# A quarter of the head tiles get their low half from GpSimd, out of an unrounded copy in SBUF

## The chip, the cores and the metric

The kernel runs on one core of one Trainium2 chip. The metric is device microseconds (us) of one execution, the median of the executions timed; lower is better.

## What is computed

Sixteen graphs of 512 nodes with 256 features each go through four layers: a gated graph layer (here "0"), two masked attention layers ("1a", "1b") with one head of width 128, one masked attention layer ("2") with one head of width 256, and one masked attention layer ("3") with 8 heads of width 32. Each ends in a layer norm. Cut to the part that the change touches, layer 3 is:

```python
q = (x @ Wq + bq).reshape(b, n, H, HD)          # H = 8, HD = 32
k = (x @ Wk + bk).reshape(b, n, H, HD)
v = (x @ Wv + bv).reshape(b, n, H, HD)
scores = jnp.einsum('bnhd,bmhd->bhnm', q, k) * scale
scores = jnp.where(mask, -inf, scores)          # mask: adj == 0
attn = jax.nn.softmax(scores, axis=-1)
h = jnp.einsum('bhnm,bmhd->bnhd', attn, v).reshape(b, n, d)
y = h @ Wo + bo + x                             # then layer norm
```

## The kernel before

**Precision by halves.** Every float32 operand of a matrix product is split in two: ScalarE copies it to a rounded "high" tile (fp32r), and another engine subtracts high from the original to leave a "low" tile. A product is then made as high x low, low x high and high x high; in layer 3 the two halves of the transposed probabilities are each multiplied with `v3`, which holds both halves of v side by side.

**A tile.** A tile is 128 rows of one head's 512 x 512 score matrix, so a head has four (`it` = 0 to 3), a batch has 32 in its heads and 12 in layers 1a, 1b and 2. Over 16 batches that is 512 head tiles and 192 others. Each passes through these steps; the lines are those of the profile:

- `S` on PE: scores into one of two banks `scores_bank` (L1300).
- `S` on DVE: mask, and row minimum of the negated scores, into `probs`, a ring of four (L1218).
- `S` on ACT: exponential in place with the row sum (L1008).
- `T` on PE: four 128 x 128 transposes into one of two banks `transposed_bank` (L1306).
- `T` on ACT: `probsT_high` from the bank (L1016). From the second head on it waits for the product `ov` of the head before, which read the same columns of `probsT_high`.
- `T` on DVE: `probsT_low` = bank minus `probsT_high` (L1225). Its signal `pt_lo` frees the bank for PE and releases the products.

In the heads, two tiles (`it` 0 and 1, or 2 and 3) feed one product `ov` on PE (8 matmuls of 256 columns, L1300), which ACT copies out (`pair_T`, L1026). Every two heads PE turns the result (`ht`), and DVE scales it into `heads_nodes` (L1252, L1254). After the heads come `hx`, `y` and the layer norm `norm`, then on GpSimd the `affine` step (L946 and L948: multiply by gamma, add beta, 128 x 1024 each) and the store.

**The order.** Nothing is scheduled at run time. `parts_of(b)` lists the steps of batch b, each with its engine, an assumed duration and its needs. `schedule()` is a greedy planner: it walks an assumed clock and, of all steps whose needs have an end, takes the one that can start first on its engine, ties by the length of work behind it and the hand-set `FRONT_FIRST` and `HEADS_FIRST`. The result `ORDER` is a fixed in-order list for each of the five queues. Two batches are in flight (`SLOTS` = 2), so a front (layers 0 to 2) of one lies among the heads of the other where the planner found it so. Steps `S` and `T` have lanes of their own next to the `main` lane of a batch. Where the planner sees PE idle for over `GAP`, `keep_busy` issues matmuls whose result nobody reads (L1351), into a bank that is free. `POOL_PORT` and `DVE_PORT` name steps of GpSimd and DVE that the planner does not let start over one another (only the DVE step is moved).

**GpSimd before.** It makes `xT_low` of layer 0 (L931), a difference of the gates (`gate_r`, L936), all affine steps, and issues the loads of `labels_T` (L919) and `mask_bias` (L926). It reads SBUF only in all of them.

Of the kernel before, what the change touches and what calls it, by code (L numbers as in the profile page):

```python
# [78 lines left out]
GAP, SHARE = 0.6, 0.65  # L79
POOL_PORT = {"affine", "z", "xT"}  # L80
DVE_PORT = {"x", "more", "wd", "in", "z", "ht"}

def parts_of(b):
# [76 lines left out]
    def tiles(units, us):  # L160

        ts = [(u, it) for u in units for it in range(NT)]
        lag = 3
        for n in range(len(ts) + lag):
            if n < len(ts):
                add("PE", ("S",) + ts[n], us, ("SP", ("stack",) + ts[n][0]) if ts[n][0][0] == "3" else None,
                    ("PE", ("ht", b - 1, 3)) if b and n == NT else None)
                add("DVE", ("S",) + ts[n], 0.61, ("PE", ("S",) + ts[n]))
            if lag <= n < len(ts) + lag:
                u, it = t = ts[n - lag]  # L170
                add("PE", ("T",) + t, TURN, ("ACT", ("S",) + t),
                    ("PE", ("ov", b, u[2] - 1, it // 2)) if u[0] == "3" and u[2] else None)
                add("ACT", ("T",) + t, 0.48, ("PE", ("T",) + t),
                    ("PE", ("ov", b, u[2] - 1, it // 2)) if u[0] == "3" and u[2] else None)
                add("DVE", ("T",) + t, 0.6, ("ACT", ("T",) + t))
            if n < len(ts):
                add("ACT", ("S",) + ts[n], 0.72, ("DVE", ("S",) + ts[n]))
            m = n - lag
            if m >= 0 and m % 2 == 1 and units[0][0] == "3":
                u, half = units[m // NT], m % NT // 2  # L180
                h = u[2]
                add("PE", ("ov", b, h, half), 1.03, ("DVE", ("T", u, 2 * half + 1)),
                    ("PE", ("ht", b - 1, 3)) if b and h == 0 else None)
                add("ACT", ("ov", b, h, half), 0.28, ("PE", ("ov", b, h, half)),
                    ("PE", ("ht", b, h // 2 - 1)) if h > 1 else ("PE", ("ht", b - 1, 3)) if b else None)
                if half and h % 2:
                    p = h // 2
                    add("PE", ("ht", b, p), TURN, ("ACT", ("ov", b, h, 1)), ("PE", ("hx", b - 1, 1)) if b and p == 0 else None)
                    add("ACT", ("ht", b, p), 0.28, ("PE", ("ht", b, p)), ("DVE", ("ht", b, p - 1)) if p else
                        ("DVE", ("ht", b - 1, 3)) if b else None)  # L190
                    add("DVE", ("ht", b, p), 1.03, ("ACT", ("ht", b, p)),
                        ("PE", ("hx", b, 0)) if p == 2 else ("PE", ("hx", b - 1, 1)) if b and not p else None)
                    if p % 2:
                        add("PE", ("hx", b, p // 2), TURN, ("DVE", ("ht", b, p)))
                        split("hx", b, p // 2)

    for layer in LAYERS:
# [14 lines left out]
        for ip in range(2):  # L212
            add("PE", ("pv", layer, b, ip), 24 * MM_HALF, ("DVE", ("T", (layer, b, 0), NT - 1)), ("DVE", ("v", layer, b, 1)))
            add("DVE", ("pv", layer, b, ip), 1.5 if ip else 1.95, ("PE", ("pv", layer, b, ip)), ("Pool", ("affine", BEFORE[layer], b)))
# [53 lines left out]
def schedule(fill):  # L268
# [35 lines left out]
    at = dict.fromkeys(todo, 0)  # L304
    groups, scores, turned, taken, meeting, port = [], [], [], 0, None, []
    for _ in range(len(parts)):
        best = None
        for k, lane in todo.items():
# [7 lines left out]
            if e == "PE":  # L316
                if meeting is not None and step != ("wd", meeting, 1):
                    continue
                if step[0] not in ("S", "T") and groups and opens(groups[-1]) not in (None, b):
                    continue  # L320

                if step[0] == "S":
                    needs += [("DVE", p) for p in scores[-2:-1]]
                elif step[0] == "T":
                    needs += [("DVE", p) for p in turned[-2:-1]]
                elif len(groups) >= GBANKS:
                    needs += reader(groups[-GBANKS])
            if e == "DVE" and step[0] == "S":

# [14 lines left out]
        if e == "PE" and start - free[e] > GAP:  # L344

            free_from = []
            for kind, users, deep in (("S", scores, 2), ("T", turned, 2), ("G", groups, GBANKS)):
                if len(users) < deep:
                    continue
                last = reader(users[-deep]) if kind == "G" else [("DVE", users[-deep])]  # L350
                if all(p in end for p in last):
# [11 lines left out]
        if e == "PE":  # L363
            (scores if step[0] == "S" else turned if step[0] == "T" else groups).append(step)
        taken += e == "DVE" and step[0] == "S"
        if step[0] == "labels":
            meeting = step[1]
# [52 lines left out]
def build(nc, x, xT, adj, adjT, wraw, wfold, wgen, bcols, rep, rep_bo, out):  # L420
    ctx = ExitStack()
    with ctx:
# [26 lines left out]

        probs = new("probs", [P, RING, N], F32)  # L450


# [317 lines left out]
        s_taken = signal("s_taken", steps("DVE", "S"))  # L770
        pt_lo = signal("pt_lo", steps("DVE", "T"))
        y_done = signal("y_done", steps("DVE", "pv", "y"))
        scaled = signal("scaled", steps("DVE", "norm"))
# [92 lines left out]
        def turned(k):  # L866
            return psT[:, t_ready.at(k) % 2, :]

        def shift_col(k):
            c = slot(k[1][1]) * NT + k[2]  # L870
            return slice(c, c + 1)

        with nc.Block() as block:
# [37 lines left out]
            def _(pool):  # L911
                for k in ORDER["Pool"]:
# [19 lines left out]
                    elif kind == "z":  # L932
                        _, b, et = k
                        s = slot(b)
                        pool.wait_ge(act_gru.sem, act_gru.at(("in", b, et)))
                        nc.gpsimd.tensor_sub(tA[s][:, et, :], xTf[s][:, et, :], tB[s][:, et, :]).then_inc(pool_d.sem, 1)  # L936
                    elif kind == "affine":
                        _, layer, b = k
# [12 lines left out]
            def _(act):  # L951
                for k in ORDER["ACT"]:
# [57 lines left out]
                    elif kind == "T":  # L1010
                        _, u, it = k
                        act.wait_ge(t_ready.sem, t_ready.at(k))
                        if u[2]:

                            act.wait_ge(g_ready.sem, g_ready.at(("ov", u[1], u[2] - 1, it // 2)))
                        nc.scalar.copy(pth[slot(u[1])][:, :, it * P:(it + 1) * P],  # L1016
                                       turned(k).rearrange("p (j i) -> p j i", j=NT)).then_inc(pt_hi.sem, 1)
                    elif kind == "ov":
# [248 lines left out]
            def _(pe):  # L1267
# [71 lines left out]
                def keep_busy(bank, n, count):  # L1339
# [4 lines left out]
                    elif bank == "T":  # L1344
                        pe.wait_ge(pt_lo.sem, pt_lo.at(steps("PE", "T")[n - 2]))
                        to = psT[:, (n + 1) % 2, :]
# [6 lines left out]
                for k in ORDER["PE"]:  # L1353
# [101 lines left out]
                    elif kind == "T":  # L1455
                        n = t_ready.at(k)
                        pe.wait_ge(p_ready.sem, p_ready.at(("S",) + k[1:]))
                        if n > 2:

                            pe.wait_ge(pt_lo.sem, pt_lo.at(steps("PE", "T")[n - 3]))  # L1460
                        turn(turned(k), [ring(k)[:, jt * P:(jt + 1) * P] for jt in range(NT)]).then_inc(t_ready.sem, 1)
                    elif kind == "pv":
                        _, layer, b, ip = k
                        s = slot(b)
                        if ip == 0:
                            pe.wait_ge(lo.sem, lo.at(("v", layer, b, 1)))
                            pe.wait_ge(pt_lo.sem, pt_lo.at(("T", (layer, b, 0), NT - 1)))
                        for j in range(2):
# [5 lines left out]
                    elif kind == "ov":  # L1474
                        _, b, h, half = k
                        i_ = slice(half * D, (half + 1) * D)
                        pe.wait_ge(lo.sem, lo.at(("v", "3", b, 1)))
                        pe.wait_ge(pt_lo.sem, pt_lo.at(("T", ("3", b, h), 2 * half + 1)))
                        t = []
# [74 lines left out]
```

## Time and profile before

| | |
|---|---|
| median of 3 runs | 2677.7 us |
| lowest and highest | 2666.39 and 2683.73 us |
| profiled execution | 2678.83 us |
| its span | 2676.9 us |
| mean granted TensorE clock | 0.979 of full |
| PE busy | 2463.3 us, 92% |
| DVE busy | 2063.0 us, 77% |
| ACT busy | 1540.2 us, 58% |
| GpSimd busy | 499.5 us, 19% |

The span is the time from the first to the last instruction of the profiled execution. An engine's busy time is the sum of its instructions' durations. On ACT and DVE the next instruction begins before the last one's duration is over, so the distance from one start to the next is shorter than the duration shown.

### The profile page before, as it was taken

Reading aid. Unit: us, or ns where it says so; the run is one execution under the profiler, and the core shown is the slowest. Engines: PE = TensorE matmul, PEld = TensorE weight load, DVE = VectorE, ACT = ScalarE, POOL = GpSimd, SP = SyncE. Lnnn points to the kernel's source line nnn. Section 1 sums busy time; section 2 is a strip of 40 time slices with the busy share of each in tenths; the row PEclk is TensorE's granted clock in tenths of the full one; section 3 lists DMA queues with packets and bytes.
Section 4 is the critical chain, followed back from the end, with each engine's and each line's share of the span. In section 5 each row is a group of like instructions: output and inputs, shape, how many; then the busy total and the mean of one; then the engine's idle time right before and its main releaser. Section 6 shows DMA issues by size and latency. Waiting matters only on the chain.

```text
span 2676.9 us, 44142 instructions
## 1 busy us (share of the span) xinstructions
PE 2463.3 (92%) x15172; PEld 2097.4 (78%) x15172; DVE 2063.0 (77%) x5413; ACT 1540.2 (58%) x3347; POOL 499.5 (19%) x255
## 2 busy tenths in 40 slices
PE   5999999998999989999899998999999999999997
PEld 3888777877788877888778887788877888778875
DVE  5677977788778887778777787777877878778886
ACT  3456764476544764448654486545774457734675
POOL 1221122111222111221121201222012210123101
PEclk7999999999999999999999999999999999999999
DMA  5001320013100221002310022100211013110111
GB/s 173 1 1 36 74 58 9 1 48 74 46 9 1 56 69 43 9 4 53 79 40 1 13 47 77 41 1 20 70 49 39 1 30 71 44 33 1 30 46 36
DMA packets 76103, 102.70 MB, mean 38 GB/s; under 512 B 13792, under 2 KB 46560, under 8 KB 75488
## 3 DMA queue, kind: packets, MB, share of 16 engines
q1 hardware_dynamic: 58976, 82.91, 11.0%
q0 software_dynamic: 16896, 16.78, 4.2%
q8 instruction: 137, 2.24, 0.4%
q14 instruction: 94, 0.77, 0.1%
HBM read 57.69 MB, written 8.39 MB: 25 GB/s over the span
## 4 chain that ended last, share of the span: by engine, by line
PE 57%; DVE 29%; issue 6%; ACT 4%; DMA 2%; SPq 1%; POOL 0%; POOLq 0%; DVEq 0%; ACTq 0%
PE group_bank L1300 36%; PE scores_bank L1300 8%; PE transposed_bank L1306 8%; DVE probsT_low L1225 4%; DVE probs L1218 4%; DVE ln_stats L1054 3%; DVE x_nodes L1060 2%; PE group_bank L1411 2%; DVE one_over_count L1130 2%; DVE q_low L1206 1%; PE group_bank L1381 1%; DVE ln_newton L1086 1%; DVE x_nodes L1093 1%; PE group_bank L1306 1%; DVE xT_low L1204 1%
## 5 line engine op out<-in xcount | busy, mean ns | idle before, releaser
L1008 ACT ACTIVATE probs<-probs,negated_row_max 128x512 f32<-128x512 f32 x704 | 509.5, 725 | 174.0 <-DVE negated_row_max L1218 172.6
L1218 DVE CUSTOM_DVE_ANT_0 probs<-scores_bank,mask_bias 128x512 f32<-128x512 f32 x704 | 469.3, 684 | 113.1 <-PE scores_bank L1300 68.2
L1225 DVE TENSOR_TENSOR probsT_low<-transposed_bank,probsT_high 128x512 fp32r<-128x512 f32 x704 | 469.2, 684 | 53.3 <-ACT probsT_high L1016 51.4
L1016 ACT CAST probsT_high<-transposed_bank 128x512 fp32r<-128x512 f32 x704 | 396.2, 585 | 117.1 <-PE transposed_bank L1306 111.8
L1306 PE MATMUL transposed_bank<-identity,probs 128*128 128x128 f32 x2816 | 406.2, 275 | 29.0 <-DVE probsT_low L1225 20.2
L1306 PEld LDWEIGHTS transposed_bank<-identity,probs 128*128 128x128 f32 x2816 | 321.8, 141 | 105.5 <-issue 42.2
L946 POOL TENSOR_TENSOR x_nodes<-x_nodes,rows_replicated 128x1024 f32<-128x1024 f32 x80 | 191.6, 2395 | 1058.5 <-PE group_bank L1411 776.3
L1300 PE MATMUL group_bank<-probsT_low,v 128*128 128x256 f32 x1024 | 278.1, 304 | 7.0 <-DVE take_more L1135 3.7
L1300 PE MATMUL group_bank<-probsT_high,v 128*128 128x256 f32 x1024 | 257.4, 284 | 0.0
L1300 PE MATMUL scores_bank<-stack_k,stack_q 96*128 96x512 f32 x512 | 202.4, 449 | 28.2 <-DMA stack_k<-q_high 12.9
L1300 PE MATMUL group_bank<-v_low,probsT_high 128*128 128x256 f32 x768 | 218.8, 285 | 6.7 <-DVE probsT_low L1225 6.7
L1300 PE MATMUL group_bank<-v_high,probsT_high 128*128 128x256 f32 x768 | 217.2, 283 | 0.0
L1300 PE MATMUL group_bank<-v_high,probsT_low 128*128 128x256 f32 x768 | 217.2, 283 | 0.0
L1300 PE MATMUL group_bank<-xT_low,weights_high 128*128 128x512 f32 x512 | 208.0, 406 | 7.4 <-DVE xT_low L1204 6.9
L1300 PEld LDWEIGHTS group_bank<-probsT_low,v 128*128 128x128 f32 x1024 | 196.3, 192 | 13.9 <-DVE take_more L1135 6.5
L1300 PE MATMUL group_bank<-xT_high,weights_low 128*128 128x512 f32 x512 | 202.2, 395 | 0.0
L1300 PE MATMUL group_bank<-xT_high,weights_high 128*128 128x512 f32 x512 | 201.5, 394 | 0.0
L1300 PEld LDWEIGHTS group_bank<-probsT_high,v 128*128 128x128 f32 x1024 | 197.2, 193 | 0.3
L948 POOL TENSOR_TENSOR x_nodes<-x_nodes,rows_replicated 128x1024 f32<-128x1024 f32 x80 | 195.2, 2440 | 6.3
L1002 ACT ACTIVATE q_high<-group_bank,bias_columns 128x512 fp32r<-128x512 f32 x160 | 109.0, 686 | 129.0 <-PE group_bank L1300 116.3
L1206 DVE SCALAR_TENSOR_TENSOR q_low<-group_bank,bias_columns,q_high 128x512 fp32r<-128x512 f32 x160 | 118.4, 747 | 62.6 <-ACT q_high L1002 62.1
L1300 PEld LDWEIGHTS group_bank<-v_low,probsT_high 128*128 128x128 f32 x768 | 146.7, 191 | 12.3 <-issue 9.9
(180 smaller groups left out, 5542.7 us busy)
## 6 DMA issues: line engine op xcount, KB each, us to landing
x_unsplit<-in_x SPq DMA_DIRECT2D x16, 512.0 KB, 4.1
x_features<-in_xT SPq DMA_DIRECT2D x16, 512.0 KB, 4.9
labels_T<-in_adjT POOLq DMA_DIRECT2D x16, 512.0 KB, 5.8
mask_bias<-in_adj POOLq DMA_DIRECT2D x16, 512.0 KB, 6.0
stack_q<-q_high SPq DMA_DIRECT2D x128, 64.0 KB, 2.0
stack_k<-q_high SPq DMA_DIRECT2D x128, 64.0 KB, 2.0
stack_q<-xT_high SPq DMA_DIRECT2D x128, 64.0 KB, 2.0
stack_k<-xT_high SPq DMA_DIRECT2D x128, 64.0 KB, 2.0
```

The lines of the kernel that those rows point to most:

```text
L946: nc.gpsimd.tensor_mul(xi[s][:], xi[s][:], g).then_inc(affine.sem, 1)
L948: nc.gpsimd.tensor_add(xi[s][:], xi[s][:], beta).then_inc(affine.sem, 1)
L1002: a = nc.scalar.activation(high, gbank(k), ACT.Identity, bias=col)
L1008: nc.scalar.activation(ring(k), ring(k), ACT.Exp, bias=nmax[:, shift_col(k)], scale=-1.0, accum_out=rsum[:, slot(u[1]), u[2], it:it + 1]). ...
L1016: nc.scalar.copy(pth[slot(u[1])][:, :, it * P:(it + 1) * P], turned(k).rearrange("p (j i) -> p j i", j=NT)).then_inc(pt_hi.sem, 1)
L1054: mark(nc.vector.bn_stats(stats[:, s, it, :], src))
L1060: a = nc.vector.scalar_tensor_tensor(out=xi[s][:, it, :], in0=gbank(k)[:, j * D:(j + 1) * D], scalar=scale[:, it:it + 1], in1=xi[s][:, it, :],
L1206: a = nc.vector.scalar_tensor_tensor(out=low, in0=src, scalar=col, in1=f32(high), op0=ALU.add, op1=ALU.subtract)
L1218: nc.vector.tensor_tensor_reduce(out=ring(k), in0=psS[:, n % 2, :], in1=mbias[slot(b)][:, it, :], scale=1.0, scalar=HIGHEST, op0=ALU.add, ...
L1225: nc.vector.tensor_sub(ptl[slot(u[1])][:, :, o], turned(k).rearrange("p (j i) -> p j i", j=NT), f32(pth[slot(u[1])][:, :, o])).then_inc(pt ...
L1300: mm = nc.tensor.matmul(ps, a, b, start=(n == 0), stop=(n == len(terms) - 1))
L1306: mm = nc.tensor.transpose(ps[:, n * P:(n + 1) * P], src, ident[:])
```

## The change

For tile `it` = 1 of each head of layer 3 (128 tiles: 16 batches x 8 heads), `T` is made in another way. ACT copies the bank twice: to `probsT_high` as before, and unrounded to a new SBUF buffer `turned_unsplit` (two slots of 128 x 512 float32). GpSimd then subtracts `probsT_high` from that copy into `probsT_low`. DVE does nothing for these tiles. The bank is now freed by the second copy of ACT, where DVE's subtraction freed it; the second copy waits until GpSimd has read the copy two pool tiles earlier. Products wait for the signal of each tile that they read, where they waited for the last one's alone. The planner's table has the new steps and costs, so that all five orders are made anew.

```diff
-POOL_PORT = {"affine", "z", "xT"}
+POOL_PORT = {"affine", "z", "xT", "T"}
+def on_pool(u, it):
+    return u[0] == "3" and it == 1
+def low_of(t):
+    return ("Pool" if on_pool(*t[1:]) else "DVE", t)
+def turned_out(t):
+    return ("ACT" if on_pool(*t[1:]) else "DVE", t)
...
-                add("ACT", ("T",) + t, 0.48, ("PE", ("T",) + t),
+                add("ACT", ("T",) + t, 0.96 if on_pool(u, it) else 0.48, ("PE", ("T",) + t),
...
-                add("DVE", ("T",) + t, 0.6, ("ACT", ("T",) + t))
+                if on_pool(u, it):
+                    add("Pool", ("T",) + t, 1.22, ("ACT", ("T",) + t))
+                else:
+                    add("DVE", ("T",) + t, 0.6, ("ACT", ("T",) + t))
...
-                add("PE", ("ov", b, h, half), 1.03, ("DVE", ("T", u, 2 * half + 1)),
+                add("PE", ("ov", b, h, half), 1.03, low_of(("T", u, 2 * half)), low_of(("T", u, 2 * half + 1)),
...
+        stage = new("turned_unsplit", [P, 2, N], F32)
...
+                    elif kind == "T":
+                        _, u, it = k
+                        o = slice(it * P, (it + 1) * P)
+                        pool.wait_ge(pt_hi.sem, pt_hi.at(k))
+                        nc.gpsimd.tensor_sub(ptl[slot(u[1])][:, :, o], staging(k).rearrange("p (j i) -> p j i", j=NT),
+                                             f32(pth[slot(u[1])][:, :, o])).then_inc(pt_lo_pool.sem, 1)
...
-                        nc.scalar.copy(pth[slot(u[1])][:, :, it * P:(it + 1) * P],
-                                       turned(k).rearrange("p (j i) -> p j i", j=NT)).then_inc(pt_hi.sem, 1)
+                        a = nc.scalar.copy(pth[slot(u[1])][:, :, it * P:(it + 1) * P],
+                                           turned(k).rearrange("p (j i) -> p j i", j=NT))
+                        if on_pool(u, it):
+                            n = staged.index(k)
+                            if n >= 2:
+                                act.wait_ge(pt_lo_pool.sem, pt_lo_pool.at(staged[n - 2]))
+                            a = nc.scalar.copy(staging(k), turned(k))
+                        a.then_inc(pt_hi.sem, 1)
...
-                            pe.wait_ge(pt_lo.sem, pt_lo.at(steps("PE", "T")[n - 3]))
+                            pe.wait_ge(*bank_read(steps("PE", "T")[n - 3]))
...
-                            pe.wait_ge(pt_lo.sem, pt_lo.at(("T", (layer, b, 0), NT - 1)))
+                            for it in range(NT):
+                                pe.wait_ge(*low_done(("T", (layer, b, 0), it)))
...
-                        pe.wait_ge(pt_lo.sem, pt_lo.at(("T", ("3", b, h), 2 * half + 1)))
+                        for it in (2 * half, 2 * half + 1):
+                            pe.wait_ge(*low_done(("T", ("3", b, h), it)))
```

## Rows read from the trace of the kernel before

**Rows 1.** The page: busy time of each engine, share of the span, instructions.
```profile
PE 2463.3 (92%) x15172; PEld 2097.4 (78%) x15172; DVE 2063.0 (77%) x5413; ACT 1540.2 (58%) x3347; POOL 499.5 (19%) x255
```

**Rows 2.** The page: chain that ended last, shares of the span by engine.
```profile
PE 57%; DVE 29%; issue 6%; ACT 4%; DMA 2%; SPq 1%; POOL 0%; POOLq 0%; DVEq 0%; ACTq 0%
```

**Rows 3.** Busy time in the two head stretches of one pair; x is instructions.
```profile
1210.00:1282.00 72.00, 67.98 (x473) 58.73 (x472) 60.80 (x156) 58.42 (x139) 6.41 (x4) 1.00 0.27 57
...
1285.00:1371.00 86.00, 79.63 (x474) 65.28 (x473) 66.63 (x161) 59.50 (x136) 10.04 (x6) 0.99 0.25 59
```

**Rows 4.** The chain within these two stretches, shares by line.
```profile
by line: PE group_bank L1300 25.7%; PE transposed_bank L1306 13.2%; PE scores_bank L1300 10.8%; DVE probs L1218 10.8%; DVE probsT_low L1225 9.5%; DMA stack_k<-q_high 7.2%; issue 6.2%; SPq L903 4.0%; DVE q_low L1206 1.9%; PE group_bank L1306
...
by line: PE group_bank L1300 31.4%; issue 12.7%; PE transposed_bank L1306 10.3%; DVE probsT_low L1225 7.5%; DVE probs L1218 5.8%; PE scores_bank L1300 3.7%; DVE one_over_count L1130 3.1%; PE group_bank L1381 2.9%; PE group_bank L1306 2.8%; 
```

**Rows 5.** Ten-us stretches: length, PE, PEld, DVE, ACT, POOL busy, clock, DMA.
```profile
1210.00:1220.00 10.00, 9.87 (x70) 8.86 (x70) 9.36 (x24) 9.39 (x24) 0.00 (x0) 1.00 0.18 45
1220.00:1230.00 10.00, 9.50 (x64) 7.66 (x62) 9.20 (x22) 9.47 (x23) 0.00 (x0) 1.00 0.32 77
...
1250.00:1260.00 10.00, 9.08 (x63) 7.57 (x61) 9.44 (x37) 7.42 (x18) 0.00 (x0) 1.00 0.17 42
...
1290.00:1300.00 10.00, 9.25 (x59) 7.06 (x58) 9.28 (x22) 9.92 (x20) 0.87 (x1) 1.00 0.27 66
1300.00:1310.00 10.00, 8.42 (x49) 6.12 (x48) 9.93 (x26) 7.98 (x22) 1.54 (x1) 1.00 0.17 42
...
1320.00:1330.00 10.00, 8.74 (x54) 6.80 (x52) 9.38 (x36) 6.45 (x16) 4.76 (x2) 1.00 0.18 42
```

**Rows 6.** Timeline of ACT in a head stretch: start, duration, line, operation.
```profile
1305.78 0.72 ACT L1008 ACTIVATE probs<-probs,negated_row_max 128x512 f32<-128x512 f32 x1
1306.41 0.19 ACT L1008 ACTIVATION_READ_ACCUMULATOR probs<-probs,negated_row_max 128x1 f32 x1
1306.50 0.57 ACT L1016 CAST probsT_high<-transposed_bank 128x512 fp32r<-128x512 f32 x1
1306.96 0.73 ACT L1008 ACTIVATE probs<-probs,negated_row_max 128x512 f32<-128x512 f32 x1
```

**Rows 7.** Timeline of GpSimd over the same pair.
```profile
1265.02 2.39 POOL L946 TENSOR_TENSOR x_nodes<-x_nodes,rows_replicated 128x1024 f32<-128x1024 f32 x1 [2.81 <-PE group_bank L1411]
...
1324.81 2.39 POOL L946 TENSOR_TENSOR x_nodes<-x_nodes,rows_replicated 128x1024 f32<-128x1024 f32 x1 [23.27 <-ACT x_nodes L992]
1327.28 2.37 POOL L948 TENSOR_TENSOR x_nodes<-x_nodes,rows_replicated 128x1024 f32<-128x1024 f32 x1
```

**Rows 8.** Durations of single lines, ns: min/median/max, first and last start.
```profile
L936 POOL TENSOR_TENSOR gate_r<-x_features,cand x32: 1276/1292/1764, 87.6 to 2420.2; 128x512 f32<-128x512 f32 x32
...
L1179 DVE SCALAR_TENSOR_TENSOR gate_r<-gate_r,cand x32: 691/691/2773, 90.2 to 2422.7; 128x512 f32<-128x512 f32 x32
...
L1254 DVE TENSOR_TENSOR heads_nodes<-heads_nodes,row_inverse x64: 424/425/427, 258.1 to 2656.2; 128x256 f32<-128x256 f32 x64
```

**Rows 9.** The chain in order of time, 1299.93 to 1311.11: start, us, what.
```profile
1300.02 0.61 DVE probsT_low L1225
...
1308.11 0.60 DVE probs L1218
1308.72 1.68 DVE one_over_count L1130 x2
1310.39 0.55 DVE n_above L1134
```

**Rows 10.** The same chain: two long waits of the pair.
```profile
1278.28 5.16 DMA stack_k<-q_high
...
1331.76 5.15 issue
1336.91 0.70 DVE unsplit L1142
```

**Rows 11.** Who waited for whom, whole span: us in total, times, longest.
```profile
PE transposed_bank L1306 <- DVE probsT_low L1225: 20.2, 55, 1.0
PEld transposed_bank L1351 <- DVE probsT_low L1225: 11.9, 21, 1.0
```

More of the change, by code:

```diff
@@ L212, in parts_of @@
         for ip in range(2):
-            add("PE", ("pv", layer, b, ip), 24 * MM_HALF, ("DVE", ("T", (layer, b, 0), NT - 1)), ("DVE", ("v", layer, b, 1)))
+            add("PE", ("pv", layer, b, ip), 24 * MM_HALF, *(low_of(("T", (layer, b, 0), it)) for it in range(NT)), ("DVE", ("v", layer, b, 1)))
             add("DVE", ("pv", layer, b, ip), 1.5 if ip else 1.95, ("PE", ("pv", layer, b, ip)), ("Pool", ("affine", BEFORE[layer], b)))
@@ L304, in schedule @@
     at = dict.fromkeys(todo, 0)
-    groups, scores, turned, taken, meeting, port = [], [], [], 0, None, []
+    groups, scores, turned, taken, meeting, port, staged = [], [], [], 0, None, [], []
     for _ in range(len(parts)):
@@ L324, in schedule @@
                 elif step[0] == "T":
-                    needs += [("DVE", p) for p in turned[-2:-1]]
+                    needs += [turned_out(p) for p in turned[-2:-1]]
                 elif len(groups) >= GBANKS:
                     needs += reader(groups[-GBANKS])
+            if e == "ACT" and step[0] == "T" and on_pool(*step[1:]):
+                needs += [("Pool", p) for p in staged[-2:-1]]
             if e == "DVE" and step[0] == "S":
@@ L349, in schedule @@
                     continue
-                last = reader(users[-deep]) if kind == "G" else [("DVE", users[-deep])]
+                last = reader(users[-deep]) if kind == "G" else [turned_out(users[-deep]) if kind == "T" else ("DVE", users[-deep])]
                 if all(p in end for p in last):
@@ L365, in schedule @@
         taken += e == "DVE" and step[0] == "S"
+        if e == "ACT" and step[0] == "T" and on_pool(*step[1:]):
+            staged.append(step)
         if step[0] == "labels":
@@ L771, in build @@
         pt_lo = signal("pt_lo", steps("DVE", "T"))
+        pt_lo_pool = signal("pt_lo_pool", steps("Pool", "T"))
+        staged = [k for k in steps("ACT", "T") if on_pool(*k[1:])]
         y_done = signal("y_done", steps("DVE", "pv", "y"))
@@ L867, in turned, with low_done, bank_read, staging @@
             return psT[:, t_ready.at(k) % 2, :]
+        def low_done(k):
+            done = pt_lo_pool if on_pool(*k[1:]) else pt_lo
+            return done.sem, done.at(k)
+        def bank_read(k):
+            done = pt_hi if on_pool(*k[1:]) else pt_lo
+            return done.sem, done.at(k)
+        def staging(k):
+            return stage[:, staged.index(k) % 2, :]
         def shift_col(k):
@@ L1344, in keep_busy @@
                     elif bank == "T":
-                        pe.wait_ge(pt_lo.sem, pt_lo.at(steps("PE", "T")[n - 2]))
+                        pe.wait_ge(*bank_read(steps("PE", "T")[n - 2]))
                         to = psT[:, (n + 1) % 2, :]
```

## The prediction

> **What bounds the kernel now.** I read the busy times first. PE leads with 92%, DVE has 77%, ACT 58%, GpSimd 19% [rows 1]. A share over the whole span says little here, because the heads and the fronts load the engines differently, so the chain that ended last comes next: PE holds 57% of it, DVE 29%, ACT 4%, GpSimd none [rows 2]. DVE thus sets the pace in a good part, though it is not the busiest engine; ACT hardly does. That speaks for taking work from DVE, even if ACT must take some.
>
> Then the place. The change touches head tiles alone. The order repeats every two batches, in about 329 us (span 2676.9 us, eight such pairs, less start and end). One pair has two head stretches of 72 and 86 us. In them PE is busy 67.98 and 79.63 us, DVE 60.80 and 66.63, ACT 58.42 and 59.50, GpSimd 6.41 and 10.04 [rows 3]. So the heads are where ACT is nearly as loaded as DVE, and the reader should keep ACT's 58% over the span out of mind. In cuts of ten us, three of the six shown have ACT at 9.39, 9.47 and 9.92; the other three have it at 7.42, 7.98 and 6.45, with DVE at 9.44, 9.93 and 9.38 [rows 5]. The chain alternates: stretches in which only PE stands in it, and stretches in which DVE instructions follow each other at 0.60 us, tile work mixed with reciprocals and norms of the other batch [rows 9].
>
> **What is removed.** 128 subtractions on DVE. Each occupies DVE for 0.60 us from start to start in the chain [rows 9], so 128 x 0.60 = 77 us. Only what stood in the chain can come back. Within the head stretches the chain has L1225 for 9.5% of 72 us and 7.5% of 86 us [rows 4], 6.8 + 6.5 = 13.3 us a pair, and 8 x 13.3 = 106 us. One tile in four goes: 106 / 4 = 27 us. That is the ceiling, since where PE is the bound the shorter DVE list gives nothing. It also needs ACT to keep up. Of the six cuts in which DVE is over 90% busy, ACT has room in three [rows 5]. I take half: **-13 us**.
>
> **What is added on ACT.** A second copy of the bank, 128x512. The first one starts at 1306.50 and the next instruction at 1306.96, so a copy occupies 0.46 us, and I take 0.48; exponential and accumulator read together take 0.72 us, from 1305.78 to 1306.50 [rows 6]. That is 128 x 0.48 = 61 us, or 16 x 0.48 = 7.7 us a pair, on top of 58.42 + 59.50 = 117.9 us in 158 us. ACT comes to 125.6 us (79%), DVE falls from 127.4 by 16 x 0.60 = 9.6 to 117.8 us (75%). On the mean there is cover: other ACT-free time of 32 us a pair. Where there is none (the three cuts at 9.39 to 9.92), ACT's idle time is 0.61 + 0.53 + 0.08 = 1.2 us in 30 us, and three copies (16 in 158 us, so 3 in 30) bring 1.44 us. What exceeds is 0.2 us a pair: **+2 us** over eight. If the cover were absent everywhere, the whole 61 us less the 27 us of DVE would stand in the chain, +34 us. The copy writes SBUF contiguously, where the first one writes in four pieces; I give it the same time.
>
> **What is added on GpSimd.** One subtraction of two SBUF operands, 128x512. GpSimd does that form in L936 in 1.29 us median, 1.28 at least and 1.76 at most [rows 8]. 128 x 1.29 = 165 us, on an engine with 81% of its time free: nothing by its mere length. It counts as latency. Before, the low half was ready 0.60 us after the high half (plus a signal each way). Now it is ready 0.48 + 1.29 = 1.77 us after it, 1.2 us later. The product of tiles 0 and 1 is what is late next, and behind that ACT's copy of tile 0 of the next head, which waits for it with everything queued on ACT behind. That copy is three tiles off, 3 x (0.72 + 0.48) = 3.6 us, and the product itself takes some 1.0 us, so 1.2 us later still fits with 1.4 us over. PE works meanwhile on the other batch or the next tile. Bounds: none late, 0; each of the 128 late by half of that, 0.6 us, +77 us, which the slack just worked out all but excludes.
>
> GpSimd's queue is in order, and that is the weak spot. The affine step is two instructions of 2.39 and 2.37 us back to back [rows 7]. If it stands ahead of a subtraction that is ready, the product waits up to 4.8 us. Within the heads of a pair two of them ran, at 1265.02 and 1324.81 [rows 7]. A subtraction comes every 158 / 16 = 9.9 us, so it meets an affine step with chance 4.8 / 9.9, about half, and then waits 2.4 us on the mean, of which 1.4 us are slack: 1.0 us exposed. 16 steps x 0.5 x 1.0 = 8 us, of which PE covers part with the other batch's products: **+5 us**.
>
> **The bank.** Its two buffers were freed by DVE 0.60 us after the high half; now by ACT after 0.48 us and without the step to another engine. PE waited 20.2 + 11.9 us for that in the whole span, the second on matmuls that only fill [rows 11]. A gain of at most a few us, taken as 0. The additional waits on PE (one more for each of 256 products) are queue entries that PE's sequencer passes while the array is busy. Taken as 0.
>
> **The shared read port.** Two-operand work from SBUF on DVE and on GpSimd shows collisions here: L1179 takes 691 ns mostly and 2773 at most, as long as an affine instruction more; L936 goes from 1292 to 1764 [rows 8]. L1218 and L1225 read PSUM and don't take part. In the heads the DVE work exposed is L1254, 64 times, which never collided before (424 to 427 ns). At a GpSimd share of 16 x 1.29 / 158 = 13% and half of 1.29 us each, eight of L1254 and about as many of the front a pair cost 16 x 0.13 x 0.65 = 1.4 us, 11 us in all if all were in the chain; DVE is so for 29%, 3 us. I leave it in the range. The Trainium skill (Perfetto Trace Analysis, Optimizing Scalar/DVE Operations) warns that GpSimd and VectorE share an SBUF read port, so that moving work between those two might not help. By that rule the gain of 13 us would be given back.
>
> **Sum.** -13 + 2 + 5 = -6 us. Against the profiled execution, 2678.83 us, that is 2673; that execution lies 1.1 us above the median, so 2672 us.
>
> **The rivals.**
> - *DVE's relief is realised in full, and more stalls vanish.* For: the chain from 1299.93 to 1311.11 is DVE alone, and its end starts the norm, the affine step, the store and then `unsplit`, which waited 5.15 us [rows 9, 10]; what comes earlier there comes earlier in whole. Against: ACT at 9.39 to 9.92 [rows 5]. It gives 27 us and up, 2650 us or less. Chance 0.22.
> - *GpSimd's queue becomes the new wait* (the one on the other side). The place is the affine step in the heads, the price the 4.8 us less 1.4 us of slack, 3.4 us, for each of 16, 54 us; less the 13 us gained, +41 us: 2719 us. It decides from about 2.4 us of exposed wait per affine step on (16 x 2.4 = 38 us, less 13 = 25). For it: the planner takes what can start first and so puts an affine step ahead of a subtraction that comes a little later. Against: it knows the cost and orders PE and ACT around it. Chance 0.13.
> - *The new order opens a wait on a transfer.* All five orders are new. The pair has two waits of 5.16 and 5.15 us, for the stacks of q and k and at `unsplit` [rows 10]. One more per pair costs 8 x 5.2 = 41 us, 2713 us with the rest as summed; one fewer brings as much, which is in the first rival. Chance 0.10.
> - *The shared port takes the gain back*: -6 + 11 = +5 us, 2683 us, within 1%. The trace bears it out for SBUF operands alone, few in the heads. Chance 0.10.
>
> **How the numbers follow.** My forecast, a small change between -20 and +15 us (2658 to 2693), has 0.45. A measurement of this kernel can tell about 1%, 27 us, from no change. Faster by more takes the first rival, of which a part ends just short of the line: 0.20. Slower takes the second and the third: 0.23. The rest, 0.57, is within. The range goes from 2640 (the ceiling of 27 us and 10 us of a vanished stall) to 2712 (just short of one more transfer wait per pair).
>
> **What the changed profile would show.** L1225 576 times at 684 ns; 128 new ACT copies to `turned_unsplit` of about 585 ns; 128 GpSimd subtractions of about 1.3 us (were they 2 us, port or layout is wrong here). DVE's share of the chain falls below 29%, ACT's rises above 4% by less. If the waits of PE for the GpSimd subtraction exceed 40 us, the second rival holds; if the waits for `stack_k` or at `unsplit` grew, the third. If L1254 goes beyond 427 ns often, the fourth. What would make the forecast wrong is ACT pacing the heads throughout, or a stall that comes or goes once in each pair.

## The result: 2.3% faster, more than the moved work could give by the prediction

| | before | after |
|---|---|---|
| median | 2675.99 us (4 runs) | 2612.27 us (4 runs) |
| ratio | | 0.9771, 95% interval 0.9749 to 0.9793 |
| span of the profiled execution | 2676.9 us | 2608.8 us |
| mean granted clock | 0.979 | 0.978 |

The prediction was 2672 us with a range of 2640 to 2712. The sign is the one forecast, the size is not: 64 us against 6 us, and outside the range. Of all executions reported below, one of 13284 us (the mask's load later, whose others took 2661 to 2675 us) is left out of its ratio as slow. The page of the changed kernel, busy times and the chain by engine, which answer to [rows 1] and [rows 2]:

```profile
PE 2410.8 (92%) x14961; PEld 2062.2 (79%) x14961; DVE 1986.1 (76%) x5285; ACT 1589.6 (61%) x3475; POOL 666.0 (26%) x383
...
PE 58%; DVE 27%; ACT 6%; issue 4%; DMA 1%; SPq 1%; POOL 0%; POOLq 0%; DVEq 0%; ACTq 0%
```

DVE lost 77 us of busy time and GpSimd won 167, as worked out (77 and 165). ACT won 49, where 61 had been worked out. DVE's share of the chain fell by two points and ACT's rose by two, where less was forecast for ACT. Busy time counts overlapping instructions once; it is not the sum of durations that the text ahead of the prediction calls it. What was not foreseen is PE: it has 52 us less busy time, with 211 instructions fewer, although its useful work is the same. The costliest groups of the page that the change touches:

```profile
L1275 DVE TENSOR_TENSOR probsT_low<-transposed_bank,probsT_high 128x512 fp32r<-128x512 f32 x576 | 382.8, 682 | 38.0 <-ACT probsT_high L1060 36.9
L979 POOL TENSOR_TENSOR probsT_low<-turned_unsplit,probsT_high 128x512 fp32r<-128x512 f32 x128 | 166.1, 1298 | 709.3 <-ACT turned_unsplit L1066 709.2
```

Single lines of the changed kernel, durations in ns as min/median/max:

```profile
L1066 ACT COPY turned_unsplit<-transposed_bank x128: 582/602/625, 241.8 to 2580.4; 128x512 f32<-128x512 f32 x128
L979 POOL TENSOR_TENSOR probsT_low<-turned_unsplit,probsT_high x128: 1269/1292/1942, 242.4 to 2581.1; 128x512 fp32r<-128x512 f32 x128
L1304 DVE TENSOR_TENSOR heads_nodes<-heads_nodes,row_inverse x64: 424/425/466, 259.0 to 2588.1; 128x256 f32<-128x256 f32 x64
L1229 DVE SCALAR_TENSOR_TENSOR gate_r<-gate_r,cand x32: 691/692/693, 88.7 to 2356.9; 128x512 f32<-128x512 f32 x32
```

Each new instruction costs what the nearest row of before said: 602 ns for the copy, 1292 ns for the subtraction. On collisions, the two DVE lines of [rows 8] now reach 466 and 693 ns at most, where one of them reached 2773. Other DVE lines have them instead: the small layer norm step `ln_newton`, 165 ns at most before, now reaches this, beside GpSimd's `xT_low` and not beside a moved subtraction:

```profile
L1136 DVE SCALAR_TENSOR_TENSOR ln_newton<-ln_std,ln_rstd x240: 161/163/2328, 99.9 to 2597.9; 128x4 f32<-128x4 f32 x120
```

The fill matmuls tell where PE's time went. They run only where the planner saw PE idle. Their groups in the kernel before, bank by bank, 880 in all:

```profile
L1351 PE MATMUL transposed_bank<-weights_high 128*128 128x512 f32 x296 | 85.6, 414 | 5.3 <-DVE probsT_low L1225 3.5
L1351 PE MATMUL scores_bank<-weights_high 128*128 128x512 f32 x312 | 83.4, 401 | 0.0
L1351 PE MATMUL group_bank<-weights_high 128*128 128x512 f32 x272 | 76.0, 406 | 0.0
```

In the changed kernel 669 of them take 198 us, where 880 took 245. With PE's idle time (2676.9 - 2463.3 = 214 us, then 2608.8 - 2410.8 = 198 us) they make up 459 us before and 396 after: 63 of the 68 us by which the spans differ are time in which PE had no useful work.

The last look is at waits. The changed kernel lacks one that stood in [rows 10]. Who waited for whom, before:

```profile
DVE unsplit L1142 <- issue: 34.9, 7, 6.0
PE scores_bank L1300 <- DMA stack_k<-q_high: 12.9, 6, 3.1
```

and after, where `unsplit` waits for nothing of the kind:

```profile
PE scores_bank L1350 <- DMA stack_k<-q_high: 3.6, 7, 0.8
PE group_bank L1350 <- POOL probsT_low L979: 0.6, 2, 0.3
```

So two theories. **A, the work:** DVE has less to do, and that is the gain. **B, the order:** the planner's lists, made anew, are the gain, and the work moved is incidental.

### The profile page after: what moved, and what is told of

Same layout as the page of the kernel before. It is cut to its first block, busy times and chain, and to the rows that moved or that the text cites. A ratio compares the mean times of both kernels' runs of the same rounds, so it can differ in the third digit from the quotient of the medians.

```text
span 2608.8 us, 44194 instructions
## 1 busy us (share of the span) xinstructions
PE 2410.8 (92%) x14961; PEld 2062.2 (79%) x14961; DVE 1986.1 (76%) x5285; ACT 1589.6 (61%) x3475; POOL 666.0 (26%) x383
## 4 chain that ended last, share of the span: by engine, by line
PE 58%; DVE 27%; ACT 6%; issue 4%; DMA 1%; SPq 1%; POOL 0%; POOLq 0%; DVEq 0%; ACTq 0%
PE group_bank L1350 38%; PE transposed_bank L1356 8%; PE scores_bank L1350 7%; DVE probs L1268 4%; DVE probsT_low L1275 3%; DVE ln_stats L1104 2%; DVE x_nodes L1110 2%; PE group_bank L1461 2%; ACT probs L1052 2%; DVE one_over_count L1180 2%; DVE ln_newton L1136 1%; DVE x_nodes L1143 1%; PE group_bank L1431 1%; DVE ln_std L1138 1%; PE group_bank L1356 1%
## 5 line engine op out<-in xcount | busy, mean ns | idle before, releaser
L1275 DVE TENSOR_TENSOR probsT_low<-transposed_bank,probsT_high 128x512 fp32r<-128x512 f32 x576 | 382.8, 682 | 38.0 <-ACT probsT_high L1060 36.9
L1356 PEld LDWEIGHTS transposed_bank<-identity,probs 128*128 128x128 f32 x2816 | 328.0, 142 | 98.7 <-ACT probs L1052 44.5
L979 POOL TENSOR_TENSOR probsT_low<-turned_unsplit,probsT_high 128x512 fp32r<-128x512 f32 x128 | 166.1, 1298 | 709.3 <-ACT turned_unsplit L1066 709.2
L1350 PE MATMUL group_bank<-probsT_high,v 128*128 128x256 f32 x1024 | 262.8, 288 | 0.0
```

Of the source, the lines that this page charges most:

```text
L979: nc.gpsimd.tensor_sub(ptl[slot(u[1])][:, :, o], staging(k).rearrange("p (j i) -> p j i", j=NT), f32(pth[slot(u[1])][:, :, o])).then_inc(p ...
L1275: nc.vector.tensor_sub(ptl[slot(u[1])][:, :, o], turned(k).rearrange("p (j i) -> p j i", j=NT), f32(pth[slot(u[1])][:, :, o])).then_inc(pt ...
L1350: mm = nc.tensor.matmul(ps, a, b, start=(n == 0), stop=(n == len(terms) - 1))
L1356: mm = nc.tensor.transpose(ps[:, n * P:(n + 1) * P], src, ident[:])
```

## Experiments: the work and the order apart

**The new work under the old order.** The planner is given the old table; its result is patched.

```diff
+PLANNING = True      # on_pool() is False while this is True
+ORDER, GROUPS, AT = schedule(FILL)
+PLANNING = False
+_moved = [k for k in ORDER["DVE"] if k[0] == "T" and on_pool(*k[1:])]
+ORDER["DVE"] = [k for k in ORDER["DVE"] if k not in set(_moved)]
+for _k in _moved:
+    AT["Pool", _k] = AT["DVE", _k]
+ORDER["Pool"] = sorted(ORDER["Pool"] + _moved, key=lambda k: AT["Pool", k])
```

> The changed kernel's work (second copy on ACT, subtraction on GpSimd, bank freed by ACT) under the order of the kernel before: the planner is given the old steps and costs, and afterwards the 128 subtractions are taken out of DVE's list and put into GpSimd's at the same assumed time. Theory A, the work: the gain of 64 us comes from what DVE no longer does, so most of it is here, 2610 to 2640 us. Theory B, the order: the gain comes from the five orders made anew, so little is here: 2660 to 2680 us, of which my own working of the relief under a fixed order (6 us) would give 2670.

Measured: 2695.62 us, ratio 1.0064 (1.0044 to 1.0085). The same work that comes with a gain of 64 us loses 18 us in the old order. Theory A falls; the time also lies above the 2660 to 2680 us that theory B allowed.

**The old work under the new order.**

```diff
+PLANNING = True      # on_pool() is True only while this is True
+ORDER, GROUPS, AT = schedule(FILL)
+PLANNING = False
+_moved = [k for k in ORDER["Pool"] if k[0] == "T"]
+ORDER["Pool"] = [k for k in ORDER["Pool"] if k[0] != "T"]
+for _k in _moved:
+    AT["DVE", _k] = AT["ACT", _k] + 0.62
+ORDER["DVE"] = sorted(ORDER["DVE"] + _moved, key=lambda k: AT["DVE", k])
```

> The reverse: the order that the planner makes for the changed kernel on PE, ACT, SP and for all else on DVE and GpSimd, but the 128 low halves are made by DVE from PSUM as before, inserted in DVE's list where ACT's first copy is assumed done; no second copy. Theory A: no gain, 2675 us or more, since DVE's list is as long as before and in an order that did not count on it. Theory B: 2600 to 2630 us.

Measured: 2624.58 us, ratio 0.9798 (0.9774 to 0.9822), against 2677.32 us before. The order alone gives 53 us; the moved work, in the order made for it, 12 us more (2624.58 - 2612.27). These 12 us are not clear of noise: by the two ratios, 0.9798 and 0.9771, it is 7 us, and their intervals overlap. Theory B holds for the larger part of the gain.

**What the moved work costs and gives with the order fixed.** Two parts of it, one at a time, in the old order. The first adds ACT's second copy only:

```diff
...
+                        if u[0] == "3" and it == 1:
+                            a = nc.scalar.copy(stage[:, u[2] % 2, :], turned(k))
+                        a.then_inc(pt_hi.sem, 1)
```

> The kernel before, its order too, with ACT's second copy of the bank for it = 1 of each head added ahead of the signal, though nobody reads the copy; DVE still makes the low half. The price of 61 us of ACT time alone in the old order. If ACT has the cover that I took for it: up to 10 us slower, 2678 to 2686. If ACT paces the heads: 34 to 61 us slower, 2710 to 2737.

Measured: 2692.44 us, ratio 1.0050 (1.0034 to 1.0066). Between the two answers: 15 us of the 61 us show. The copy stands ahead of the signal to DVE, as in the changed kernel, so the 15 us hold the later signal too.

The second takes DVE's 128 subtractions out and puts nothing in their place. Cut to the lists, and shown against the first experiment; ACT also makes one copy instead of two, and PE takes the bank and starts the products as soon as that copy is done:

```diff
 _moved = [k for k in ORDER["DVE"] if k[0] == "T" and on_pool(*k[1:])]
 ORDER["DVE"] = [k for k in ORDER["DVE"] if k not in set(_moved)]
-for _k in _moved:
-    AT["Pool", _k] = AT["DVE", _k]
-ORDER["Pool"] = sorted(ORDER["Pool"] + _moved, key=lambda k: AT["Pool", k])
```

> The order of the kernel before, in which DVE's subtraction of the 128 tiles is left out and nobody does it, so the low halves of these tiles are stale; ACT makes one copy, which frees the bank. It is the relief of DVE alone. The prediction took 13 us for it with a ceiling of 27 us: 2650 to 2664 us if that step holds. If an order made by hand-set times cannot use the room (theory B), within 5 us of 2677.

Measured: 2659.03 us, ratio 0.9930 (0.9911 to 0.9950), against 2675.54: 17 us. The step of the prediction on DVE's relief is not contradicted, but the 17 us are more than relief: here no product waits for the low half of these tiles, which in the kernel before comes 0.60 us after the high half. With all parts at +18 us, what is left for the subtraction on GpSimd is 18 + 17 - 15 = +20 us, if the parts add. That holds both the low half coming later, counted from the high half, and what the subtraction does to DVE. The chain of the three kernels, shares by engine, first both parts and GpSimd, then the copy alone, then the relief alone:

```profile
PE 54%; DVE 25%; ACT 9%; issue 7%; DMA 2%; SPq 1%; POOL 1%; POOLq 0%; DVEq 0%; ACTq 0%
```

```profile
PE 53%; DVE 24%; ACT 12%; issue 6%; DMA 2%; SPq 1%; POOL 0%; POOLq 0%; ACTq 0%; DVEq 0%
```

```profile
PE 60%; DVE 24%; issue 6%; ACT 6%; DMA 2%; SPq 1%; POOL 0%; POOLq 0%; ACTq 0%; DVEq 0%
```

The copy alone takes ACT from 4% to 12% of the chain, where DVE falls by five points: in these stretches ACT took DVE's place. And GpSimd is waited for in the old order, which it hardly is in the new one (0.6 us above). In the kernel with both parts and GpSimd:

```profile
PE group_bank L1357 <- POOL probsT_low L986: 7.3, 11, 2.5
```

The other part of the +20 us is on DVE. Both kernels have the same DVE instructions, yet DVE is busy 2004.7 us with GpSimd's subtractions and 1989.8 without them. The lines that grew most, without them and with them:

```profile
L1137 DVE SCALAR_TENSOR_TENSOR ln_newton<-ln_std,ln_rstd x240: 161/163/166, 100.9 to 2650.7; 128x4 f32<-128x4 f32 x120
L1312 DVE TENSOR_TENSOR nan_without_edge<-nan_without_edge,row_has_edge x16: 161/163/1021, 309.9 to 2643.7; 128x4 f32<-128x4 f32 x16
```

```profile
L1143 DVE SCALAR_TENSOR_TENSOR ln_newton<-ln_std,ln_rstd x240: 161/163/1220, 101.1 to 2674.5; 128x4 f32<-128x4 f32 x120
L1318 DVE TENSOR_TENSOR nan_without_edge<-nan_without_edge,row_has_edge x16: 161/1004/1304, 315.9 to 2667.6; 128x4 f32<-128x4 f32 x16
```

In the kernel with the subtractions, 15 of these instructions take about 1 us or more. Each ends together with a GpSimd instruction, nine of them with a moved subtraction and six with an affine step. At 1256.45, for instance, an `ln_newton` takes 1.22 us, beside a moved subtraction from 1256.35 that takes 1.30. So the collisions cost up to 15 us here. How the 20 us divide between them and the later low half was not measured.

## Experiments: how far the order alone goes

**One hand-set priority changed in the kernel before.**

```diff
-    "PE": {"S": 10, "T": 80, "ht": 80, "ov": 40},
+    "PE": {"S": 0, "T": 80, "ht": 80, "ov": 40},
```

> The kernel before with one hand-set priority changed (PE, scores of the heads, 10 to 0), which alters nothing but the orders. It says how far the order alone moves the time. Theory A: within 10 us of 2676. Theory B: another time by 20 us or more, either way.

Measured: 2643.45 us, ratio 0.9869 (0.9848 to 0.9890): 34 us faster with no work changed.

**A planner that believes DVE lighter.**

```diff
-                add("DVE", ("T",) + t, 0.6, ("ACT", ("T",) + t))
+                add("DVE", ("T",) + t, 0.45 if u[0] == "3" else 0.6, ("ACT", ("T",) + t))
```

> The kernel before, whose planner is told that DVE's subtraction in the heads takes 0.45 us where it knows 0.60, three quarters on the mean; the work stays as it is. Two forms of theory B are told apart. B1, room: the planner makes a better order whenever it believes DVE lighter, and the order stays better when DVE is not: 2620 to 2650 us. B2, chance: orders of a greedy planner scatter by some 30 us with any change of its table, and this one can fall on either side of 2677.

Measured: 2640.45 us, ratio 0.9865 (0.9831 to 0.9899). It is in the range of B1, but B2 allowed it as well.

**A searched order for the kernel before.**

```diff
-    "DVE": {"T": 80, "high": 10, "more": 20, "norm": -10, "q": 80, "rc": -40, "x": -20, "xt": 10},
+    "DVE": {"T": 80, "high": 10, "more": 20, "norm": -20, "q": 80, "rc": 0, "x": -20, "xt": 10},
...
-    "ACT": {"S": -20, "ht": -20, "k": 40},
+    "ACT": {"S": -20, "ht": -20, "k": 60},
```

> The kernel before with three hand-set priorities changed (DVE norm -10 to -20 and rc -40 to 0 in the fronts, ACT k 40 to 60 in the heads), picked among 240 random changes of the priorities as the one whose order the planner itself rates shortest. Theory B says that much or all of the gain is to be had without moving any work: 2610 to 2630 us. If the moved work is what lets an order be short, 2635 us or more.

Measured: 2624.28 us, ratio 0.9801 (0.9777 to 0.9825). Three numbers in a table give 51 us, with no work moved.

**The same nudge in the changed kernel** (scores' priority 10 to 0).

> The changed kernel with the priority of the scores of the heads on PE changed from 10 to 0, the nudge that made the kernel before 34 us faster. B1: the changed kernel is good under any order, within 15 us of 2612. B2: it scatters like the kernel before, by 30 us, here upward: 2640 us.

Measured: 2591.14 us, ratio 0.9682 (0.9664 to 0.9700). Both expectations were wrong: it moves by 21 us, and downward. This is the fastest kernel of the study.

**Its order with the old work.** The diff is that of the old work under the new order, with the priority changed too.

> The order of the fastest kernel so far (the changed kernel with the scores' priority 0, 2591 us), but with the 128 low halves made by DVE as before and no second copy. By the pair measured under the other priority (2612 with the moved work, 2625 without) the moved work itself is worth 12 us in an order made for it: 2603 us. If it is worth more in a tighter order: 2615 to 2645 us.

Measured: 2620.04 us, ratio 0.9788 (0.9770 to 0.9806). The moved work is worth 2620 - 2591 = 29 us here, and this is clear of noise, where the 12 us in the first order made for it are not.

**A searched order for the changed kernel.**

```diff
-    "ACT": {"S": -20, "v": -10},
+    "ACT": {"S": -20, "v": -50},
```

> The changed kernel with one priority changed (ACT v of the fronts, -10 to -50), among the best of 240 random changes by the planner's own rating. If that rating says what the chip does, 2600 to 2608 us; but after_other_order, which it rates worse than the changed kernel, came out 21 us faster, so anything from 2590 to 2640 us is open. No theory hangs on it but the one that orders scatter: then it differs from 2612 by 10 us or more.

Measured: 2626.54 us, ratio 0.9823 (0.9803 to 0.9844): 14 us slower than the changed kernel, although the planner rates it shorter. The planner's rating doesn't rank orders that are this close.

| work \ order | that of before | new | new, priority 0 | other |
|---|---|---|---|---|
| old | 2676 | 2625 | 2620 | 2643, 2640, 2624 |
| moved | 2696 | 2612 | 2591 | 2627 |

The order of the kernel before is the slowest of the planner's six measured with its work. The moved work loses 18 us in an order not made for it, and wins 12 us (7 by the ratios) and 29 us in two that were.

## Experiments: what is wrong with the old order

The timeline of SP's queue in the kernel before, at the end of the affine step of [rows 7] (1329.65):

```profile
1329.96 0.51 SPq L903 DMA_DIRECT2D stack_q<-xT_low  x1
1330.51 1.23 SPq L903 DMA_DIRECT2D stack_q<-xT_high  x2
1331.78 0.59 SPq L903 DMA_DIRECT2D stack_k<-xT_high  x1
1332.41 0.59 SPq L903 DMA_DIRECT2D stack_k<-xT_low  x1
1333.04 0.59 SPq L903 DMA_DIRECT2D stack_k<-xT_high  x1
1333.68 0.58 SPq L906 DMA_DIRECT2D out<-x_nodes  x1
```

The prediction took this wait for the end of a DVE stretch that came late. The list says otherwise: the affine step was done 4.0 us before the store was issued. Six stack transfers stand ahead of the store in SP's list and take 3.7 us to issue. The store lands at about 1336.9; DVE's `unsplit`, which overwrites the stored tile, waits for it, with head tiles queued behind it on DVE. For 16.7 us (1331.8 to 1348.5) PE made no scores of a head. In the changed kernel the affine step ends at 1279.15 and the store goes out at once:

```profile
1272.62 0.59 SPq L941 DMA_DIRECT2D stack_k<-xT_high  x1
1279.18 0.39 SPq L944 DMA_DIRECT2D out<-x_nodes  x1
```

The wait stands in all kernels so far with the old order (34.5 to 37.0 us in all), and in none of the new orders but the searched one of before, which has 6.3 us of it.

**The store ahead of the stacks.**

```diff
+for _n in range(1, len(ORDER["SP"])):
+    _k = ORDER["SP"][_n]
+    if _k[0] == "store" and _k[1] < CHAIN - 1 and ORDER["SP"][_n - 1][0] == "stack":
+        ORDER["SP"][_n - 1:_n + 1] = [_k, ORDER["SP"][_n - 1]]
```

> The kernel before with one swap in SP's list, at 8 of the 16 batches: the store of the finished batch goes ahead of the last head's six stack transfers of the other batch instead of behind them. In the trace of before the affine step ended at 1329.65, the store was issued at 1333.68 behind those six and DVE's unsplit waited for it until 1336.91, with head tiles queued behind it; 34.9 us of such waits in the run. If this wait costs what it lasts (theory C: a good part of the gain of the new order is this stall gone), the store lands 4 us earlier in each of 7 pairs: 25 to 30 us faster, about 2648 us. If other work was hidden under it, under 8 us faster.

Measured: 2659.66 us, ratio 0.9935 (0.9919 to 0.9951): 17 us, between the two. The wait fell from 34.9 to this:

```profile
DVE unsplit L1146 <- issue: 10.5, 7, 3.1
```

**No store in the way at all.** It leaves out the stores of 14 of the 16 batches, and the wait for them at the end.

```diff
...
+                        if b < CHAIN - SLOTS:
+                            continue
...
-                            dve.wait_ge(stored[slot(b)], 16 * uses(b - SLOTS))
+                            dve.wait_ge(affine.sem, affine.at(("affine", "3", b - SLOTS, "shifted")))
```

> The kernel before without the stores of the first 14 batches, and DVE's unsplit waiting for the affine step of two batches ago instead of for the store; every other list is the same. It leaves out output. It takes the whole stall of some 5 us a pair away. Theory C: 35 to 42 us faster, 2634 to 2641 us, which would be over half of what the new order gave with the old work (54 us). Otherwise under 10 us faster.

Measured: 2660.77 us, ratio 0.9938 (0.9919 to 0.9957), 16 us. The last 10 us of waiting were worth nothing that can be told from noise. Of 35 us of a stall 16 to 17 are real; the rest brought nothing, most likely because other waits lay under it, which was not shown. Theory C is right in kind and half right in size.

**The mask's load later.**

```diff
+for _b in range(2, CHAIN, 2):
+    ORDER["Pool"].remove(("adj", _b))
+    ORDER["Pool"].insert(ORDER["Pool"].index(("xT", _b)) + 1, ("adj", _b))
```

> The kernel before with one move in GpSimd's list, at 7 of the 16 batches: the load of mask_bias goes behind the subtraction xT_low of the same batch, some 25 us later and still 30 us ahead of its first reader. In the trace of before it was issued at 1274.80, and the stacks of q and k issued from 1275.19 on landed 5.16 us after the last issue where 2.0 us is the median. If that collision is a stall worth its length: 2.7 to 3.2 us in each of 7 pairs, 19 to 22 us faster, 2655 us. If it is hidden or not caused by the load: within 5 us of 2677.

Measured: 2666.10 us, ratio 0.9967 (0.9953 to 0.9981), 9 us faster, but not for the reason given. The wait for the stacks is as it was:

```profile
PE scores_bank L1303 <- DMA stack_k<-q_high: 12.2, 7, 2.1
```

So the load of `mask_bias` was not what held them in the main, and what brought the 9 us wasn't found.

**Both moves.**

> Both moves at once: the store ahead of the stacks in SP's list (17 us faster alone) and the load of mask_bias later. It asks how much of the 52 us that the new order gave with the old work is these two waits on transfers. Additive with the above: about 35 us faster, 2640 us. If the pair is bound elsewhere as soon as one is gone: 15 to 20 us faster, 2658 us.

Measured: 2653.64 us, ratio 0.9924 (0.9906 to 0.9942): 22 us of the 53 that the new order gave with the old work, and near the sum of the two alone (17 + 9 = 26), not the 35 forecast.

Where the others are can be placed for one pair, though not named. One pair of batches, cut at the loads of x and at the first scores of a head stretch, before and with the new order and old work (columns as in [rows 3]; second head stretch, front, first head stretch):

```profile
952.68:1042.75 90.07, 82.89 (x480) 68.10 (x481) 67.88 (x163) 59.55 (x136) 10.04 (x6) 0.96 0.25 58
1042.75:1208.89 166.14, 155.84 (x933) 134.67 (x933) 126.21 (x350) 71.35 (x138) 45.36 (x20) 0.98 0.05 15
1208.89:1283.57 74.68, 69.09 (x478) 59.68 (x477) 61.91 (x158) 59.28 (x141) 6.41 (x4) 1.00 0.27 58
```

```profile
943.49:1026.36 82.87, 78.00 (x471) 65.70 (x471) 66.45 (x161) 60.32 (x137) 11.28 (x7) 0.98 0.27 63
1026.36:1177.86 151.50, 141.79 (x870) 122.23 (x871) 115.08 (x328) 65.96 (x129) 39.72 (x17) 0.99 0.05 16
1177.86:1262.30 84.44, 79.52 (x527) 68.45 (x526) 71.53 (x184) 64.88 (x152) 11.10 (x6) 0.98 0.25 51
```

With the fill in each (9.65, 17.70, 3.48 us before; 6.35, 14.92, 2.59 us in the new order), PE without useful work is 90.07 - 82.89 + 9.65 = 16.8 us, then 28.0 and 9.1; in the new order 11.2, 24.6 and 7.5. Of 10.5 us in this pair, 5.6 lie in the stretch with the store, 3.4 in the front, 1.6 in the other head stretch. Eight such pairs would give 84 us, more than the 53 measured, so this pair gains more than most, and its shares are not those of the whole. The same rows show that the new order has more PE instructions in the first head stretch (527 for 478) and fewer in the front (870 for 933): more of the front lies under the heads, so it laps the two batches further. That this lapping is the cause of the remaining 31 us was not tested.

## Why the prediction was wrong in size, and right in sign by luck

- **What bounds the kernel:** PE with DVE in alternation, ACT near full in the heads. Held; ACT went from 4% to 6% of the chain, DVE from 29% to 27%.
- **Relief of DVE, -13 us, ceiling 27 us:** -17 us in the old order, with the wait for the low half gone too. Within its bounds as a term. What failed is that the ceiling was also made the end of the range, with 10 us for a vanished stall. It bounds the relief under a fixed order only.
- **Second copy, +2 us:** measured +15 us. The term was too small. ACT's idle time in ten-us cuts [rows 5] was read as cover; that it doesn't lie where the copy comes, in front of the signal that PE's bank and the low half wait for, is the likely reason, but no run had the copy elsewhere. The sum had a slip as well: an excess of 0.2 us in the 30 us of three cuts was taken for that of a pair's 158 us, half of whose cuts were as full.
- **Low half later, +5 us:** some +20 us by difference in the old order, together with the collisions on DVE, and 7.3 us of PE's waits; 0.6 us of PE's waits in the new order. Its size depends on the order. The second rival (41 us slower) did not come: 119 of the 128 subtractions found GpSimd idle and waiting for the copy.
- **So the sum for a fixed order, -6 us, would have been +18 us,** and the three terms were the smaller part of the matter. The sign came out right only because the new order brought more than that: a sum with its terms rightly sized would have forecast the other sign.
- **The step that failed:** "The new order opens a wait on a transfer", priced as one wait of 5.2 us a pair more or fewer, with a chance of 0.10 one way and folded into the first rival the other way. The sum itself has no term for the new orders at all. The wait for the store did go, and it was named in [rows 10]. But an order made anew moved the time by 53 us, and other orders of unchanged work by 34 to 57 us. A diff that changes a planner's table replaces five lists, and I priced the entries of the table, not the lists.
- **First rival** (relief in full and stalls vanishing, 2650 us or less): the nearest to what came, again too small, since it gave the stalls 10 us of the range.
- **Shared port:** the prediction looked at the wrong lines, L1254 and the gates, and left out the small DVE steps of the layer norm. In the changed kernel L1304 reached 466 ns where it was 427, and L979 1942 ns with a median of 1292. But `ln_newton` reached 2328 ns there, and L1304 2632 ns in the fastest kernel, beside `xT_low` and affine steps. Over the whole span it was no loss: apart from the low halves' line, DVE's groups of instructions add up to the same time before and after within 1 us, since other collisions went. In the old order it was up to 15 us. The Trainium skill (Perfetto Trace Analysis, Optimizing Scalar/DVE Operations) warns that such an offload might not help because of the port the two engines share; here it lost 18 us in the old order and helped by 12 and 29 us in orders made for it, and DVE's tile work, which reads PSUM, kept its 682 to 684 ns.

## What to carry to other kernels

Where a program's order comes from a planner, a change of work is two changes. Replay the old lists with the new work and the new lists with the old work before the gain is put down to either; here they gave +18 and -53 us of -64. The two don't add up to it, because the moved work gains only in an order that counts on it. And shake the planner's priorities before moving work: three numbers gave 51 us, and the moved work was worth 29 us in one order made for it, and 12 us, not clear of noise, in another.

A wait in the list of waits is a bound on what its removal brings, not the gain: 35 us of waiting for the store were worth 16 to 17.

## What was not expected of the hardware

A copy of a 128x512 bank on ACT has a duration of 602 ns and can be followed by the next instruction after 0.49 us, and yet 128 of them cost 15 us, a quarter of the 61 us that they occupy, on an engine that was busy for 58% of the span. A DVE instruction of 128x4 elements with a median of 163 ns took up to 2328 ns beside a GpSimd instruction. Otherwise the hardware did what the rows of before said: the median instruction times carried over within 3%.
